# Writing the operand stacks of a full attention to rows nine apart instead of eight neighbours

## The chip, the cores and the metric

The kernel runs on one core of a Trainium2 chip. The metric is the device time of one execution in microseconds (us); of several executions the median counts.

## The reference, cut to what matters

The input x has 4 sequences of 512 tokens with 128 features. Three blocks follow one another: half a windowed transformer of two layers (`_L0_ffn_ref`), a full causal attention (`_L0_attn_ref`), and the windowed transformer again.

```python
x = x + 0.5 * _L0_ffn_ref(_layernorm(x), ...)
x = x + _L0_attn_ref(_layernorm(x), W_attn, b_attn, W_proj, b_proj)
x = x + 0.5 * _L0_ffn_ref(_layernorm(x), ...)
```

The change is in the middle block alone:

```python
qkv = x @ W_attn.T + b_attn                  # 16 heads of 8 dimensions
q, k = q * f, k * f                          # a factor for each position
att = einsum('bhqd,bhkd->bhqk', q, k) / sqrt(8)
att = softmax(where(causal, att, min))
y = einsum('bhqk,bhkd->bhqd', att, v) @ W_proj.T + b_proj
```

## The kernel before, in words

The program is written by hand for each engine, with semaphores between them; the order of each queue is the order in the code. The first and the third part (`layers(0)`, `layers(1)`) run the windowed transformer in a software pipeline of steps over tiles of 128 tokens. Between them TensorE runs `ROUNDS` = 36 rounds of the full attention. A batch has 16 heads, taken two at a time, so eight rounds belong to each of the four batches (b = 0 to 3).

The scores are a bf16 product with the accuracy of three bf16 parts. q and k of a batch (`qkf`, in the memory of `rstd`) are split by ScalarE and GpSimd into three parts each, `partb` (in the memory of `nsq`; semaphores `m_p1`, `m_p2`, `m_p3`). The row of a partition of `partb` is one dimension of one head: partition 16 d + h, 512 tokens of bf16, 1 KB. For the product all nine pairs of parts of the 8 dimensions must lie one below the other along the contraction: 72 rows, each with all 16 heads. These are the stacks `qstb[k]` and `kstb[k]`, two sets, used in turn (k = b % 2), both in `arena`. A copy therefore reads 128 partitions of 1 KB and writes 8 partitions of 16 KB, 128 KB in all. `stack_parts(b)` on SyncE issues 18 of them for a batch: three parts, for each three places in either stack.

Below the 72 rows `qstb` has three more, 72 to 74, for the three parts of the negated row maximum, and `kstb` has ones there. Before, both products (`s_unit`, L801, scores for the maximum; `st_unit`, L815, transposed scores for the exponential) read 96 rows. For `s_unit` the maximum's rows must be zero, so `set_slot` clears `qstb`'s rows 64 to 95 (L1602) and sets `kstb`'s to one (L1603), and a transfer ahead of each batch's copies (L517) clears rows 72 to 74 again, from rows 76 to 78. The later `stack_max(n)` (L508) writes the maxima with three small transfers for every second round.

In each round VectorE takes the row maxima of the five `s_unit` products (`max_unit`, L1469 to L1475). From round 4 on (`LAG`) the same round also has the three `st_unit` products of the pair four rounds earlier, whose exponentials ScalarE takes (L1124, L1127); and slots for the other work of the attention.

What sets the order around the copies: SyncE issues `stack_parts(0)` as soon as the parts of batch 0 are there, in the drain of the first transformer. `stack_parts(1)`, `(2)` and `(3)` stand in its queue ahead of `stack_max(2)`, `(6)` and `(10)`, so behind the maxima of the pair of rounds before, about halfway through the batch before. `s_unit` waits at the first round of a batch (rounds 0, 8, 16, 24) until all of the batch's transfers have landed: `m_stk` at `STACKED` times the batches. Round 0 also waits for `x_ready` 8, the last piece of the residual sum behind the first transformer (VectorE, L1407 and L1409). `partb` is overwritten for the next batch when `m_stk` says that the copies are through.

Of the kernel before, what the change touches and what calls it, by code (L numbers as in the profile page):

```python
# [35 lines left out]
BATCH, SEQ, DIM = 4, 512, 128  # L36
# [7 lines left out]
NH, HD = 16, DIM // 16  # L44
BIG = -1e30
ARENA = 27216

# [62 lines left out]
def macaron(nc, x, W_attn, b_attn, W_proj, b_proj, wqkv, q_scale, k_scale, wo, ln_g, ln_b,  # L112
# [6 lines left out]
    with ctx:  # L119
        def sb(name, shape, dt=F):  # L120
            return ctx.enter_context(nc.sbuf_tensor(name, shape, dt))

        def sem(name):
            return ctx.enter_context(nc.semaphore(name))


        PS = ctx.enter_context(nc.psum_tensor("PS", [128, 8, 512], F))
# [32 lines left out]

        arena = sb("arena", [128, ARENA])
        at = [0]

        def carve(*shape):
            n = int(np.prod(shape))
            v = arena[:, at[0]:at[0] + n]
            at[0] += n
            if len(shape) == 2:
                v = v.rearrange("p (a b) -> p a b", a=shape[0])
            if len(shape) == 3:  # L170
                v = v.rearrange("p (a b c) -> p a b c", a=shape[0], b=shape[1])
            if len(shape) == 4:
                v = v.rearrange("p (a b c d) -> p a b c d", a=shape[0], b=shape[1], c=shape[2])
            return v
# [36 lines left out]
        stacks_0 = carve(2 * NH * SEQ // 2 + V_SLOT)  # L211
        assert at[0] <= ARENA

        def stack(k, i):


            n = NH * SEQ // 2
            return (stacks_0, stacks_1)[k][:, i * n:(i + 1) * n]

        def v_slot(k):  # L220


            return (stacks_0, stacks_1)[k][:, NH * SEQ:]

        def v_heads(k):
            return v_slot(k)[:, 0:TILES * NH * (HD + 1)].rearrange("p (t h d) -> p t h d", t=TILES, h=NH)

        qstb, kstb = ([stack(k, i).bitcast(BF).rearrange("p (h t) -> p h t", h=NH) for k in range(2)]
                      for i in range(2))
        qkf = rstd[:, 1:3, :]  # L230
        partb = nsq[:, 1:4, :].bitcast(BF).rearrange("p i (c t) -> p i c t", c=2)
# [83 lines left out]
        stack_rows = sem("stack_rows")  # L315
# [8 lines left out]
        m_stk = sem("m_stk")  # L324
# [72 lines left out]


        PAIRS, LAG = 8 * BATCH, 4
        STACKED = 16 * (2 * 3 * 3 + 1)  # L400

        def slots(r):

# [39 lines left out]
        def s_units(n):  # L443

            h = 2 * (n % 8)
            return [[(0, h, 3)], [(0, h, 2), (384, h, 0)], [(0, h + 1, 3)],
                    [(0, h + 1, 2), (384, h + 1, 0)], [(0, h, 1), (256, h + 1, 1)]]

        def st_units(n):

            h = 2 * (n % 8)
            return [[(0, 0, h, 0), (1, 0, h, 1), (1, 384, h, 3)],
                    [(2, 0, h + 1, 0), (3, 0, h + 1, 1), (3, 384, h + 1, 3)],
                    [(4, 0, h, 2), (4, 256, h + 1, 2)]]
# [37 lines left out]
        @block.sync  # L492
        def _(sp):
            for dst, src, b in load_x[0::2]:
                sp.dma_start(dst, src).then_inc(x_loaded[b], 16)
            for dst, src in load_first:
                sp.dma_start(dst, src).then_inc(first_loaded, 16)
            for dst, src in load_w1:
                sp.dma_start(dst, src).then_inc(w1_loaded, 16)
            for dst, src in load_rest:  # L500
                sp.dma_start(dst, src).then_inc(rest_loaded, 16)

            def stack_max(n):

                b, g = n // 4, n % 4
                sp.wait_ge(m_m4, n + 1)
                for i in range(3):
                    sp.dma_start(qstb[b % 2][72 + i:73 + i, 4 * g:4 * g + 4, :],  # L508
                                 mpartb[0:16, i, :]).then_inc(max_stacked[g], 16)

            def stack_parts(b):

                k = b % 2
                sp.wait_ge(zeroed, 2 + min(b, 1))
                if b >= 2:
                    sp.wait_ge(m_st, 24 * (b - 1))
                sp.dma_start(stack(k, 0)[72:75, :], stack(k, 0)[76:79, :]).then_inc(m_stk, 16)  # L517
                for i, done in enumerate((m_p1, m_p2, m_p3)):
                    sp.wait_ge(done, b + 1)
                    q, kk = (partb[:, i, c, :] for c in range(2))  # L520
                    for j in range(3):
                        r, s = 24 * i + 8 * j, 24 * j + 8 * i
                        sp.dma_start(kstb[k][s:s + 8, :, :], kk).then_inc(m_stk, 16)
                        sp.dma_start(qstb[k][r:r + 8, :, :], q).then_inc(m_stk, 16)

            def window_values(n):

                j = n % 4
                sp.wait_ge(v_ready, n + 1)
                if n >= 2:  # L530
                    sp.wait_ge(pv_done, n - 1)
                sp.dma_start(vm[0:64, j % 2, :], v_s[0:64, j, :]).then_inc(vm_done[j % 2], 16)
                sp.dma_start(vm[64:128, j % 2, :], v_s[64:128, (j + 3) % 4, :]).then_inc(vm_done[j % 2], 16)

            sp.wait_ge(zeroed, 1)
            for n in range(8 * BATCH):
                window_values(n)
            stack_parts(0)
            for n in range(4 * BATCH):
                b = n // 4 + 1  # L540
                if b < BATCH and n in (2, 6, 10):
                    stack_parts(b)
                stack_max(n)
            sp.wait_ge(m_pv, 4 * BATCH - 4)
            for l in range(LAYERS):
                sp.dma_start(wq_in[:, l, :], wqkv[l]).then_inc(w_again, 16)
            sp.wait_ge(zeroed, 4)
            for n in range(8 * BATCH, 16 * BATCH):
                window_values(n)
            for b in range(BATCH):  # L550
                sp.wait_ge(out_sb, b + 1)
                sp.dma_start(out[b].rearrange("(n p) f -> p n f", p=128),
                             otok[:, b, :].rearrange("p (n f) -> p n f", f=DIM)
                             ).then_inc(stored, 16)
            sp.wait_ge(stored, 16 * BATCH)
# [3 lines left out]
        def _(pe):  # L559
            mm, tr = nc.tensor.matmul, nc.tensor.transpose  # L560
# [230 lines left out]
            def s_unit(n, i):  # L791

                u, k = 5 * n + i, (n // 8) % 2
                if i == 0 and n % 8 == 0:
                    pe.wait_ge(m_stk, STACKED * (n // 8 + 1))
                if u >= 2:
                    pe.wait_ge(m_max, u - 1)
                for col, h, qt in s_units(n)[i]:
                    w = 128 * (qt + 1)
                    o = PS[:, 5 + u % 2, col:col + w]  # L800
                    mm(o, qstb[k][0:96, h, 128 * qt:128 * qt + 128], kstb[k][0:96, h, 0:w],  # L801
                       start=True, stop=False)
                    last = mm(o[:, w - 128:w], identb, mask_qk, start=False, stop=True)  # L803
                last.then_inc(m_s, 1)

            def st_unit(n, i):

                k = (n // 8) % 2
                if i == 0 and n % 2 == 0:
                    pe.wait_ge(max_stacked[n // 2 % 4], 48 * (n // 8 + 1))  # L810
                if n:
                    pe.wait_ge(m_exp, 3 * (n - 1) + i + 1)
                for bank, col, h, kt in st_units(n)[i]:
                    w = SEQ - 128 * kt
                    mm(PS[:, bank, col:col + w], kstb[k][0:96, h, 128 * kt:128 * kt + 128],  # L815
                       qstb[k][0:96, h, 128 * kt:SEQ], start=True, stop=False)
                    last = mm(PS[:, bank, col:col + 128], identb, mask_kq, start=False, stop=True)  # L817
                last.then_inc(m_st, 1)

# [115 lines left out]
        def _(act):  # L935
# [145 lines left out]
            def slot(what, n):  # L1081
# [19 lines left out]
                if what == "k":  # L1101
                    act.wait_ge(m_f, 2 * n + 2)
                    if n:
                        act.wait_ge(m_stk, STACKED * n)
                    A(partb[:, 0, :, :], qkf, ACT.Copy).then_inc(m_p1, 1)
# [435 lines left out]
        def _(pool):  # L1541
            P = nc.gpsimd
# [56 lines left out]

            def set_slot(k):  # L1600

                P.memset(stack(k, 0)[64:96, :], 0.0)  # L1602
                P.memset(kstb[k][64:96, :, :], 1.0).then_inc(stack_rows, 1)  # L1603
                pool.wait_ge(stack_rows, k + 1)
                P.memset(v_slot(k)[:, TILES * NH * (HD + 1):], 0.0)
                P.memset(v_heads(k)[:, :, :, HD:HD + 1], 1.0).then_inc(zeroed, 1)
# [39 lines left out]
            pool.wait_ge(x_ready, 8)  # L1646
            pool.wait_ge(m_p3, 1)
            set_slot(1)
            for b in range(1, BATCH):
                parts(b)  # L1650
# [32 lines left out]
```

## Time and profile before

| | us |
|---|---|
| median of three runs | 1182.56 |
| lowest, highest | 1175.9, 1182.62 |
| the profiled execution | 1172.38 |
| its span in the trace | 1170.3 |
| TensorE busy | 960.2 (82%) |
| VectorE busy | 814.1 (70%) |
| ScalarE busy | 675.5 (58%) |
| GpSimd busy | 450.7 (39%) |

All times in the trace count from the start of the span. TensorE's mean granted clock over the span is 0.931 of full speed. A row of a timeline or of a list of groups names line, engine, operation, output and input tile, and in brackets how long the engine had been idle before it and what released it. PE is TensorE's matrix product, DVE is VectorE, ACT ScalarE, POOL GpSimd, and SPq the queue in which SyncE issues transfers.

### The profile page before, as it was taken

The numbers are of one execution on the slowest core, as the hardware profiler recorded it, in microseconds if no ns is written. First come the engines' busy times: TensorE is split into PE (matmuls) and PEld (weight loads), VectorE is DVE, ScalarE is ACT, GpSimd is POOL, SyncE is SP. The second block draws the span as 40 slices with busy tenths as digits, with TensorE's granted clock in tenths as the row PEclk, the third lists the DMA queues.
The fourth block names the chain that finished last, engine by engine and source line by source line (L and its number), as shares of the span: only waits on it lengthen the run. The fifth ranks groups of instructions, "written<-read, shape, count | busy, mean of one in ns | idle before, by whom it ended". The sixth has DMA issues, their size and how long they took to land. (4 is left out here: it accounts for less than half of the span.)

```text
span 1170.3 us, 23926 instructions
## 1 busy us (share of the span) xinstructions
PE 960.2 (82%) x8487; PEld 663.0 (57%) x8487; DVE 814.1 (70%) x1365; ACT 675.5 (58%) x1839; POOL 450.7 (39%) x357
## 2 busy tenths in 40 slices
PE   6679999999999775383949499689999989999975
PEld 4566767667667452151626255367667676676652
DVE  4797978878788742282838365488779788787852
ACT  3557767667776543041635246467776676677742
POOL 3555536446455713110101000466455354464520
PEclk9789999999999987586979789999999999999997
DMA  6001010101010004323140501001010101010110
GB/s 209 19 19 29 21 24 18 28 20 28 19 27 18 18 12 50 31 29 57 16 70 7 78 4 56 10 19 28 18 27 18 28 19 29 19 27 18 27 28 18
DMA packets 30500, 36.25 MB, mean 31 GB/s; under 512 B 5539, under 2 KB 21203, under 8 KB 30419
## 3 DMA queue, kind: packets, MB, share of 16 engines
q1 hardware_dynamic: 28959, 34.81, 15.0%
q8 instruction: 41, 0.67, 0.3%
q10 hardware_dynamic: 1152, 0.52, 0.2%
q14 instruction: 28, 0.23, 0.1%
q0 software_dynamic: 320, 0.01, 0.0%
HBM read 7.68 MB, written 1.05 MB: 7 GB/s over the span
## 5 line engine op out<-in xcount | busy, mean ns | idle before, releaser
L999 ACT ACTIVATE arena<-PS,arena 128x128 f32<-128x128 f32 x512 | 180.3, 378 | 148.7 <-DVE arena L1253 148.7
L1565 POOL TENSOR_TENSOR arena<-arena,sinT 128x512 f32<-128x512 f32 x128 | 188.3, 1492 | 186.1 <-DVE arena L1210 186.1
L1584 POOL TENSOR_TENSOR arena<-arena 128x1024 f32<-128x1024 f32 x64 | 121.4, 1897 | 70.2 <-DVE arena L1261 70.2
L621 PE MATMUL PS<-arena 128*64 128x128 f32 x1024 | 129.7, 282 | 14.2 <-DVE arena L1245 13.1
L801 PE MATMUL PS<-arena 96*128 96x128 bf16 (+3 forms) x256 | 72.3, 325 | 83.5 <-DMA arena<-nsq 76.9
L621 PEld LDWEIGHTS PS<-arena 128*64 128x64 f32 x1024 | 115.4, 141 | 44.3 <-issue 40.0
L623 PE MATMUL PS<-arena 128*64 128x128 f32 x1024 | 131.0, 283 | 0.0
L1578 POOL TENSOR_TENSOR arena<-arena 128x256 f32<-128x256 f32 x64 | 70.7, 1105 | 142.4 <-DVE arena L1224 138.8
L1124 ACT ACTIVATE arena<-PS 128x1024 f32<-128x1024 f32 x64 | 65.0, 1024 | 90.3 <-PE PS L817 90.1
L623 PEld LDWEIGHTS PS<-arena 128*64 128x64 f32 x1024 | 115.4, 141 | 0.0
L999 ACT ACTIVATION_READ_ACCUMULATOR arena<-PS,arena 128x1 f32 x512 | 110.9, 217 | 0.0
L598 PE MATMUL PS<-C,arena 128*128 128x128 f32 x512 | 70.5, 282 | 37.7 <-POOL arena L1578 31.0
L579 PE MATMUL PS<-wqkv_s,h_in 128*128 128x512 f32 x192 | 89.3, 465 | 11.8 <-DVE h_in L1192 8.1
L1469 DVE TENSOR_REDUCE arena<-PS 128x1 f32<-128x512 f32 x64 | 43.6, 681 | 74.8 <-PE PS L803 74.6
L598 PEld LDWEIGHTS PS<-C,arena 128*128 128x128 f32 x512 | 58.3, 145 | 65.5 <-POOL arena L1578 36.2
L1253 DVE TENSOR_REDUCE arena<-PS 128x4 f32<-128x512 f32 x128 | 84.1, 683 | 15.9 <-PE PS L623 14.6
L1210 DVE TENSOR_TENSOR arena<-PS,arena 128x1024 f32<-128x1024 f32 x64 | 78.3, 1223 | 19.0 <-ACT arena L971 18.7
L1224 DVE TENSOR_TENSOR arena<-arena,cosT 128x1024 f32<-128x1024 f32 x64 | 86.4, 1350 | 0.7
L801 PEld LDWEIGHTS PS<-arena 96*128 96x128 bf16 x256 | 26.4, 103 | 103.7 <-DMA arena<-nsq 53.4
L1198 DVE TENSOR_REDUCE arena<-arena 128x16 f32<-128x1024 f32 x64 | 76.3, 1193 | 9.9 <-ACT arena L953 9.9
L652 PE MATMUL PS<-arena 128*64 128x64 f32 x2048 | 73.7, 225 | 7.8 <-ACT arena L1009 2.8
L581 PE MATMUL PS<-wqkv_s,h_in 128*128 128x512 f32 x192 | 77.8, 405 | 0.0
(155 smaller groups left out, 2238.6 us busy)
## 6 DMA issues: line engine op xcount, KB each, us to landing
arena<-arena SPq DMA_DIRECT2D x128, 128.0 KB, 2.3
arena<-nsq SPq DMA_DIRECT2D x72, 128.0 KB
arena<-in_L_ffn_wqkv_dram SPq DMA_DIRECT2D x4, 768.0 KB, 5.7
out_dram<-arena SPq DMA_DIRECT2D x4, 256.0 KB, 2.3
arena<-constants_dram SPq DMA_DIRECT2D x1, 768.0 KB, 7.0
arena<-arena SPq DMA_DIRECT2D x48, 4.0 KB, 1.7
w_s<-in_L_ffn_w_dram SPq DMA_DIRECT2D x1, 682.0 KB, 7.9
arena<-in_L_attn_x_dram ACTq DMA_DIRECT2D x8, 64.0 KB, 3.2
```

The costliest lines, as they stand in the source:

```text
L579: mm(out, hi, w_hi, start=True, stop=False)
L581: return mm(out, lo, w_hi, start=False, stop=True)
L598: last = tr(tr_ps[:, i * 128:(i + 1) * 128], qr[:, i * 128:(i + 1) * 128], ident)
L621: mm(o[0:64].rearrange("p (a c) -> p a c", a=2), qz[:, h, 0:64], split, start=False, stop=h % 4 == 3)
L623: last = mm(o[64:128], qz[:, h, 64:128], keys, start=False, stop=h % 4 == 3)
L801: mm(o, qstb[k][0:96, h, 128 * qt:128 * qt + 128], kstb[k][0:96, h, 0:w], start=True, stop=False)
L999: last = A(p_s[:, k, h, :], sc_ps[:, h * 128:(h + 1) * 128], ACT.Exp, bias=nmax[:, k, h:h + 1], accum_out=den[:, k, h:h + 1])
L1210: V.tensor_tensor(qn.rearrange("p (g d) -> p g d", d=DH), qk_ps.rearrange("p (g d) -> p g d", d=DH), rn.rearrange("p (g o) -> p g o", o=1) ...
L1224: V.tensor_tensor(rc.rearrange("p (c h d) -> p c h d", c=2, h=HEADS), qn.rearrange("p (c h d) -> p c h d", c=2, h=HEADS), cosT[:, L % 2, j ...
L1253: V.reduce_max(nmax[:, k, h], PS[:, 3 + half, :].rearrange("p (h n) -> p h n", h=4), AX, negate=True).then_inc(max_done if half else maxlo ...
L1565: last = P.tensor_tensor(rs[:, 512 * c:512 * c + 512].rearrange("p (h a d) -> p h a d", h=HEADS, a=2), swapped, sinT[:, L % 2, j, c, :].re ...
L1584: P.tensor_tensor(p_s[:, k, :, :], p_s[:, k, :, :], rden[:, k, :].rearrange("p (h o) -> p h o", o=1).broadcast_to((128, HEADS, 128)), ALU. ...
```

## The change

The copies of part i at place j go to the rows c, c + 9, c + 18, ... c + 63, with c = 3 i + j for q and c = 3 j + i for k, instead of to the eight neighbours from 24 i + 8 j and 24 j + 8 i. The sum over the 72 rows is the same, in another order. `s_unit` reads 72 rows and `st_unit` 75. With that the transfer of zeros ahead of the copies is dropped (`STACKED` goes from 304 to 288), and `set_slot` fills only `kstb`'s rows 64 to 95 with ones, written as 32-bit words that hold two bf16 ones each.

```diff
+TWO_ONES = float(np.array([0x3F803F80], np.uint32).view(np.float32)[0])
-        STACKED = 16 * (2 * 3 * 3 + 1)
+        STACKED = 16 * 2 * 3 * 3
@@ stack_parts(b), SyncE
-                sp.dma_start(stack(k, 0)[72:75, :], stack(k, 0)[76:79, :]).then_inc(m_stk, 16)
                 for i, done in enumerate((m_p1, m_p2, m_p3)):
                     sp.wait_ge(done, b + 1)
-                    q, kk = (partb[:, i, c, :] for c in range(2))
                     for j in range(3):
-                        r, s = 24 * i + 8 * j, 24 * j + 8 * i
-                        sp.dma_start(kstb[k][s:s + 8, :, :], kk).then_inc(m_stk, 16)
-                        sp.dma_start(qstb[k][r:r + 8, :, :], q).then_inc(m_stk, 16)
+                        r, s = slice(3 * i + j, 72, 9), slice(3 * j + i, 72, 9)
+                        sp.dma_start(kstb[k][s, :, :], partb[:, i, 1, :]).then_inc(m_stk, 16)
+                        sp.dma_start(qstb[k][r, :, :], partb[:, i, 0, :]).then_inc(m_stk, 16)
@@ s_unit(n, i), TensorE
-                    mm(o, qstb[k][0:96, h, 128 * qt:128 * qt + 128], kstb[k][0:96, h, 0:w],
+                    mm(o, qstb[k][0:72, h, 128 * qt:128 * qt + 128], kstb[k][0:72, h, 0:w],
@@ st_unit(n, i), TensorE
-                    mm(PS[:, bank, col:col + w], kstb[k][0:96, h, 128 * kt:128 * kt + 128],
-                       qstb[k][0:96, h, 128 * kt:SEQ], start=True, stop=False)
+                    mm(PS[:, bank, col:col + w], kstb[k][0:75, h, 128 * kt:128 * kt + 128],
+                       qstb[k][0:75, h, 128 * kt:SEQ], start=True, stop=False)
@@ set_slot(k), GpSimd
-                P.memset(stack(k, 0)[64:96, :], 0.0)
-                P.memset(kstb[k][64:96, :, :], 1.0).then_inc(stack_rows, 1)
+                P.memset(stack(k, 1)[64:96, :], TWO_ONES).then_inc(stack_rows, 1)
```

## Rows read from the trace of the kernel before

**Rows 1.** The page's 40 slices: tenths busy, and the granted clock in tenths.

```profile
PE   6679999999999775383949499689999989999975
PEclk9789999999999987586979789999999999999997
```

**Rows 2.** Waits, 400 to 760 us: us in total, times, longest.

```profile
PE PS L801 <- DMA arena<-nsq: 76.9, 4, 25.4
```

**Rows 3.** Timeline of all engines, 455 to 487 us: start, us, instruction.

```profile
462.47 0.69 DVE L1409 SCALAR_TENSOR_TENSOR xT<-yT,xT 64x512 f32<-64x512 f32 x1
463.21 3.50 POOL L1602 MEMSET arena<- 32x4096 f32 x1 [15.40 <-DVE xT L1409]
...
485.63 0.58 PE L801 MATMUL PS<-arena 96*128 96x512 bf16 x1 [25.45 <-DMA arena<-nsq]
```

**Rows 4.** Timeline of SyncE's issues, 415 to 680 us.

```profile
442.35 0.71 SPq L523 DMA_DIRECT2D arena<-nsq  x1
443.11 0.61 SPq L524 DMA_DIRECT2D arena<-nsq  x1
...
464.22 2.36 SPq L524 DMA_DIRECT2D arena<-nsq  x1
...
513.63 0.75 SPq L517 DMA_DIRECT2D arena<-arena  x1
...
577.63 0.74 SPq L517 DMA_DIRECT2D arena<-arena  x1
...
640.69 0.74 SPq L517 DMA_DIRECT2D arena<-arena  x1
```

**Rows 5.** Timeline of TensorE at the starts of batches 1, 2 and 3.

```profile
548.63 0.61 PE L801 MATMUL PS<-arena 96*128 96x512 bf16 x1 [18.56 <-DMA arena<-nsq]
...
610.94 0.61 PE L801 MATMUL PS<-arena 96*128 96x512 bf16 x1 [14.17 <-DMA arena<-nsq]
...
674.75 0.61 PE L801 MATMUL PS<-arena 96*128 96x512 bf16 x1 [18.76 <-DMA arena<-nsq]
```

**Rows 6.** Windows: length, PE PEld DVE ACT POOL busy, clock, DMA share, GB/s.

```profile
444.00:444.50 0.50, 0.49 (x2) 0.00 (x0) 0.00 (x0) 0.00 (x0) 0.50 (x1) 1.00 0.48 152
...
446.00:446.50 0.50, 0.31 (x1) 0.30 (x2) 0.00 (x0) 0.13 (x1) 0.50 (x1) 1.00 0.57 51
...
536.00:548.00 12.00, 0.00 (x0) 0.00 (x0) 0.00 (x0) 0.00 (x0) 0.00 (x0) 0.50 0.50 74
...
724.00:727.00 3.00, 2.70 (x26) 1.69 (x24) 0.29 (x1) 2.67 (x4) 0.00 (x0) 1.00 0.80 281
```

**Rows 7.** DMA issues: times, KB each, median us from issue to landing.

```profile
arena<-arena SPq DMA_DIRECT2D x128, 128.0 KB, 2.3
...
arena<-arena SPq DMA_DIRECT2D x48, 4.0 KB, 1.7
...
arena<-arena SPq DMA_DIRECT2D x4, 48.0 KB
```

**Rows 8.** Windows around the restarts and in a wait of batch 3.

```profile
488.00:490.00 2.00, 1.95 (x10) 0.78 (x8) 1.84 (x4) 0.00 (x0) 0.00 (x0) 0.50 0.00 0
...
550.00:552.00 2.00, 2.00 (x12) 1.35 (x11) 0.88 (x4) 1.02 (x1) 0.00 (x0) 0.50 0.00 0
...
554.00:556.00 2.00, 2.00 (x32) 0.73 (x24) 0.51 (x2) 0.14 (x1) 0.00 (x0) 1.00 0.01 2
...
658.00:660.00 2.00, 0.00 (x0) 0.00 (x0) 0.00 (x0) 0.00 (x0) 0.00 (x0) 0.94 0.60 77
```

**Rows 9.** Groups by line and form: busy us, mean ns of one.

```profile
L803 PE MATMUL PS<-cb 128*128 128x128 bf16 x256 | 51.6, 233 | 0.0
...
L801 PE MATMUL PS<-arena 96*128 96x128 bf16 x64 | 15.0, 235 | 0.0
```

**Rows 10.** Timeline of GpSimd in the drain of the first transformer.

```profile
397.21 6.95 POOL L1603 MEMSET arena<- 32x8192 bf16 x1
...
416.54 0.72 POOL L1578 TENSOR_TENSOR arena<-arena 128x256 f32<-128x256 f32 x1 [9.67 <-DVE arena L1224]
```

## The prediction

> **What bounds the kernel now.** I read the page's slices first. TensorE is near 0.9 busy nearly everywhere, with one stretch of holes: in the slices 16 to 23 (one is 29.3 us, so about 440 to 670 us) it falls to 3 or 4 tenths four times, and its granted clock falls with it [rows 1]. That is the full attention, and the changed transfers lie there. Next the list of waits over 400 to 760 us: the score product of L801 waited 76.9 us in four pieces for transfers from `nsq`, which are the copies of `stack_parts` [rows 2]. One piece stands at the start of each batch. So the question of this case is when the last of a batch's 18 copies lands, against when TensorE could start without it.
>
> For batch 0 the timeline gives both. SyncE issued the first copy at 442.35, the product started at 485.63: 43.3 us. Without the wait it could have started when VectorE had finished the last piece of the residual (L1409, 462.47 + 0.69 = 463.16; GpSimd's memset, released by the same signal, starts at 463.21) [rows 3, 4]. That is 20.8 us after the first issue. For batches 1 to 3 I take the first issue, which is that of the zero rows (513.63, 577.63, 640.69 [rows 4]), and the start and the wait of the first product (548.63 after 18.56, 610.94 after 14.17, 674.75 after 18.76 [rows 5]). The stacks were complete 35.0, 33.3 and 34.1 us after the first issue; TensorE had been there after 16.4, 19.1 and 15.3 us. Below I call the time from first issue to landing X; it now is 43, 35, 33, 34.
>
> **What sets X.** Three things could: SyncE's issue, the DMA engines, or where the bytes go. Issue takes 0.61 us, some 0.65 with the gap (443.11 after 442.35 plus 0.71) as long as nothing pushes back; late in the batch it takes 2.36 us, so the queue is full and SyncE is the one that waits [rows 4]. The windows show the queue's side [rows 6]: a share of 0.57 of the engines busy, steadily, but at 51 GB/s, which is 51 / (0.57 x 16) = 5.6 GB/s for one busy engine; while batch 1 waits, 74 GB/s at 0.50, 9.3 for each. The weight reload at 724 us, which writes all 128 partitions, has 281 GB/s at 0.80: 22 for each. The stack's engines are therefore busy but held up. Each copy reads 128 partitions and writes only 8, so I put the hold-up at the destination: eight neighbouring rows.
>
> The Trainium skill bears on this (SBUF — State Buffer, section "Door 1: The DMA port swizzle"): DMA bandwidth depends on how many of 16 ports the partitions reach, four neighbours share one and a distance of 32 comes back to the same one; so eight aligned neighbours reach 2, and rows nine apart reach 8. At that page's ceiling of 435 GB/s for 16, two ports carry 54 GB/s, and batch 0's windows agree with their 51. By it eight ports would carry 218 GB/s, 0.60 us for a copy, so that issue would set the pace and the gain would be the largest that is worked out below.
>
> **The copies, priced.** There is no transfer in this trace to eight spread rows, so I bound it. Lower end: issue alone, 18 x 0.65 = 11.8, plus 1.7 us for a small transfer to land [rows 7]: X = 13.5. Upper end: a copy of the same 128 KB between 64 partitions and 64 lands in 2.3 us, a small one in 1.7 [rows 7], so 0.6 us is its data. The windows cannot show engines per copy, but a share near one half says that about half of the 16 work on the stack; at half the engines 0.6 becomes 1.2 us: X = 18 x 1.2 + 1.7 = 23.3. Nearest to the changed copy is the very first copy of batch 0, from the same rows with the same pieces, with nothing ahead of it: for half a microsecond it ran at 152 GB/s at a share of 0.48 (20 GB/s for each busy engine), before everything settled at 51 [rows 6]. It shows what source and engines can give; that it wrote eight neighbours too speaks against my reading, unless the first bytes only filled a path that then backed up, as the fall to a third at an unchanged share suggests. 131,072 B / 152 GB/s = 0.86 us; X = 18 x 0.86 + 1.7 = 17.2. I take that.
>
> Then the waits. Batch 0: landed 17.2 us after 442.35, at 459.6, before 463.2: saves 485.6 - 463.2 = 22.4. Batch 1: 17.2 against 16.4, a wait of 0.8 left: 18.56 - 0.8 = 17.8. Batch 2: 17.2 against 19.1, none left: 14.2. Batch 3: 17.2 against 15.3, 1.9 left: 16.9. Together 71.3 us. All of it is on the path, since in those stretches VectorE, ScalarE and GpSimd wait for TensorE too (the other engines' columns are zero from 536 to 548 [rows 6]).
>
> **The clock.** After each long wait TensorE restarts at a granted clock of 0.50, its lower level of 1.2 GHz, while busy 2.00 us of 2.00, and is back at 1.00 from 554 us in batch 1 [rows 8]: 5.4 us of full work at half clock after 548.63, which cost half, 2.7. The other two late batches look alike; I count 2.5 each, 7.5. Batch 0's first rounds also start at 0.50 with TensorE 1.95 of 2.00 busy [rows 8], but VectorE is nearly as busy there (1.84) and takes part of the loss: 1.5. A wait of 2 us leaves the clock up: TensorE went idle in batch 3 at 674.75 - 18.76 = 656.0 us, and from 658 to 660 the clock still was 0.94 [rows 5, 8]. Against this I charge 2 us in all for a thing that the long waits gave for free: ScalarE and VectorE emptied their backlog in them, and the restarted rounds ran without waiting for either. Sum: 71.3 + 7.5 + 1.5 - 2 = 78.3.
>
> **The edits that I cost at nothing.** The zero transfer is gone: one issue of 0.75 at the head of each batch; I counted X from the first issue in either kernel, so its 0.75 is inside the saving (in batch 0 it is issued well ahead of them). Its 48 KB go between three rows and three [rows 7]; where they drained ahead of the copies they are in the old X. Fewer rows in the products: a moving row of 128 columns costs 235 ns over 96 rows and 233 over 128 rows [rows 9], so 72 or 75 rows are no cheaper. Two memsets become one, without the 6.95 us of bf16 memset (L1603), twice. In the drain of block 0 it delays GpSimd's rotation, but L1578 behind that waited another 9.67 us for VectorE's L1224 [rows 10]; if that cover were gone it would be 7 us. The second one ends at about 463.21 + 3.5 + 6.95 = 474 us, and its first user, `stack_parts(1)`, comes at 513.63. `stack_max(2)` of each batch is queued on SyncE behind the copies, and gets out earlier with them; its reader, the transposed product of the same round, comes after the stack's own wait, so it neither adds nor saves.
>
> **Rivals.** (a) The sources take over. The copies read 1 KB pieces from 128 partitions with about half the engines; if several engines then get in each other's way at the source, the pace is the 1.2 us of the upper end, X = 23.3. Batch 0 lands at 465.7 and saves 20.0; the waits left are 6.9, 4.2 and 8.0, which save 11.7, 10.0 and 10.8. The clock still falls in at least two of them: 2 back. 54 us in all, 1128. For it: the copies between 64 and 64 partitions of [rows 7], spread on both sides, are not faster than this for one engine. Against it: the first copy's 152 GB/s.
>
> (b) Nothing changes at the destination, and the pace is one of engines: about half of the 16, with 1 KB pieces. Then only the zero transfers are saved, 2 us in each late batch: 1177. The steady 0.57 speaks for it, the first copy's 152 GB/s from the same number of engines against it. A rule of the Trainium skill gives this case (DMA: Bandwidth & Descriptors, "Why a DMA increments its semaphore by 16 and not by 1"): the number of engines is the largest up to 16 that divides the outermost sizes of both sides, so 8 for 128 against 8 partitions. It stays 8 with the rows nine apart; the trace's share near one half agrees.
>
> (c) Slower: the zero transfer was useful. Batch 0's copies started on an idle queue, and X was 43.3; in batches 1 to 3 a zero transfer from three rows ran directly ahead, and X was 33 to 35. If its unequal load on the engines set them out of step, so that they wrote different rows' neighbourhoods at once, taking it away puts all batches at 43.3: 8.3 + 10.0 + 9.2 = 27.5 us more, 1210. It decides only if the spread rows bring nothing themselves, since with a pace under 1.9 us for a copy any step is better than 35 us.
>
> **How the numbers follow.** The profiled execution took 1172.38 us for a span of 1170.3; the three timed runs lie at 1175.9 to 1182.62, median 1182.56. The sum is made against the span, 1170.3 - 78.3 = 1092.0, which is a run of 1094; against the median, 1104. Chances: forecast 0.66, (a) 0.18, (b) 0.09, (c) 0.07. At X = 13.5 all 73.9 us of waiting go, 81 in sum, 1101; a spread of the runs like the present 10 us reaches 1090 from there. The range must take in (a) at 1128 with some more wait: 1088 to 1136. A measurement of this kernel can tell about 1% (12 us) from no change; (b) is inside that. Faster by over 1%: 0.84; within: 0.09; slower: 0.07.
>
> **What the changed profile would show.** The wait of L801 for `nsq` near 3 us in all instead of 76.9; in batch 0 the first product at about 463, released by VectorE; X near 17 in every batch and no longer larger in batch 0; issues of L524 near 0.65 to 0.9 us throughout; windows of the copies at 130 to 150 GB/s with the share still about one half; the clock at 1.00 from 530 us on; L801's duration for 128 columns still near 235 ns. It would be wrong if the windows show 50 to 80 GB/s again (b, c), or if waits of 4 to 8 us stay (a).

## The result and the profile after

The changed kernel takes 1103.03 us (median of 4 runs, 1101.58 to 1108.2), the kernel before 1179.23 us (4 runs, 1170.51 to 1182.62): a ratio of 0.936, with a 95% interval of 0.932 to 0.940. The forecast was 1104 against 1182.56. The profiled execution of the changed kernel is the longest of its four, 1108.2 us with a span of 1105.6; that of the kernel before was one of its shorter ones. So the two spans differ by 64.7 us and the medians by 76.2. Two of the executions behind the experiments, one of the kernel before (1348.25 us) and one of the bridge kernel (1380.7 us), ran in a slow state, with a mean granted clock of 0.69 and 0.64; they count in the medians and ranges of their groups and not in the ratios.

The page's slices of the changed kernel, tenths busy and granted clock, answer to [rows 1]. One slice is now 27.6 us. The four holes are gone; what is left of them is a 6, a 7 and an 8 in the slices 16, 17 and 18, and a clock that is still down there and, to 8 tenths, in the slices 21 and 23.

```profile
PE   6778999989999986789999997789999999999966
PEclk8789999999999998769989899899999999999996
```

Timeline of SyncE's issues and of TensorE at the first product of batches 0, 1, 2, 3 (L800 is the old L801, L522 and L523 are the copies), to be held against [rows 3, 4, 5]:

```profile
439.85 0.73 SPq L522 DMA_DIRECT2D arena<-nsq  x1
440.63 0.62 SPq L523 DMA_DIRECT2D arena<-nsq  x1
...
451.40 0.61 SPq L523 DMA_DIRECT2D arena<-nsq  x1
...
489.15 0.68 SPq L522 DMA_DIRECT2D arena<-nsq  x1
...
539.45 0.68 SPq L522 DMA_DIRECT2D arena<-nsq  x1
...
591.39 0.68 SPq L522 DMA_DIRECT2D arena<-nsq  x1
```

```profile
459.66 0.39 PE L800 MATMUL PS<-arena 72*128 72x512 bf16 x1 [3.03 <-DVE xT L1408]
...
511.32 0.38 PE L800 MATMUL PS<-arena 72*128 72x512 bf16 x1
...
559.82 0.39 PE L800 MATMUL PS<-arena 72*128 72x512 bf16 x1 [1.24 <-DMA arena<-nsq]
...
607.44 0.39 PE L800 MATMUL PS<-arena 72*128 72x512 bf16 x1 [1.15 <-DMA arena<-nsq]
```

Batch 0's product is released by VectorE's residual, batch 1's by nothing, and batches 2 and 3 wait 1.24 and 1.15 us for the copies. The last issue of batch 0 begins 11.6 us after the first and takes 0.61 us: nothing pushes back. Windows of the changed kernel (columns as in [rows 6]), first the copies, with the last traffic of batches 0 and 1:

```profile
441.50:442.00 0.50, 0.45 (x2) 0.00 (x0) 0.02 (x1) 0.00 (x0) 0.48 (x1) 1.00 0.46 141
...
443.00:447.00 4.00, 1.14 (x3) 0.34 (x3) 0.69 (x1) 2.73 (x5) 2.12 (x1) 1.00 0.54 166
447.00:450.00 3.00, 3.00 (x5) 1.21 (x6) 0.00 (x0) 1.44 (x3) 0.00 (x0) 0.67 0.55 183
...
456.50:457.00 0.50, 0.13 (x1) 0.00 (x0) 0.33 (x1) 0.00 (x0) 0.00 (x0) 1.00 0.03 10
457.00:457.50 0.50, 0.00 (x0) 0.00 (x0) 0.49 (x2) 0.00 (x0) 0.00 (x0) 1.00 0.00 0
...
505.00:505.50 0.50, 0.50 (x7) 0.39 (x6) 0.50 (x2) 0.00 (x0) 0.00 (x0) 1.00 0.02 6
505.50:506.00 0.50, 0.50 (x8) 0.48 (x6) 0.45 (x2) 0.45 (x1) 0.00 (x0) 1.00 0.00 0
```

The share of busy engines is what it was, 0.54 against 0.57 [rows 6]. The bytes are three times as many: 166 and 183 GB/s instead of 51. The first copy's 141 is now no exception: all of them go at that pace or a little above it. Counted from the first issue, the stacks are complete after some 17.3 us (traffic ends at about 457.1, 439.85 was the first issue), 16.3 (505.5 - 489.15), 20.4 (559.82 - 539.45) and 16.1 (607.44 - 591.39): X was 43, 35, 33, 34.

Now the clock, in other windows of the same kernel:

```profile
463.00:482.00 19.00, 15.83 (x52) 7.04 (x53) 12.19 (x27) 2.54 (x4) 0.44 (x3) 0.50 0.01 2
...
490.00:503.00 13.00, 13.00 (x82) 7.12 (x80) 6.46 (x16) 4.70 (x5) 0.57 (x1) 0.51 0.51 168
504.00:550.00 46.00, 43.59 (x415) 26.79 (x418) 35.81 (x84) 27.40 (x35) 4.26 (x2) 1.00 0.11 34
560.00:562.00 2.00, 1.85 (x13) 1.12 (x12) 1.29 (x2) 0.41 (x1) 0.00 (x0) 0.67 0.00 0
562.00:568.00 6.00, 6.00 (x39) 2.55 (x41) 3.07 (x9) 1.64 (x2) 0.00 (x0) 0.54 0.01 2
568.00:580.00 12.00, 12.00 (x120) 7.10 (x113) 10.11 (x22) 6.58 (x9) 2.14 (x1) 1.00 0.01 2
...
608.00:614.00 6.00, 5.96 (x35) 3.11 (x39) 3.68 (x10) 2.05 (x2) 0.00 (x0) 0.54 0.01 2
```

TensorE is at half clock for 19 us from 463 and for 13 us from 490, at work in both, and for some 7 us from 561 and again from 608, right behind the starts of batches 2 and 3. What that costs is seen from the time of each batch between its first product and TensorE's arrival at the next one's (for batch 3, to its last transposed product, whose start is the last start of L815 before and L814 after):

```profile
L815 PE MATMUL PS<-arena x256: 219/320/634, 507.8 to 732.0; 96*128 96x512 bf16 x32, 96*128 96x128 bf16 x32, 96*128 96x384 bf16 x32, 96*128 96x256 bf16 x32
```

```profile
L814 PE MATMUL PS<-arena x256: 219/326/634, 483.2 to 665.7; 75*128 75x512 bf16 x32, 75*128 75x128 bf16 x32, 75*128 75x384 bf16 x32, 75*128 75x256 bf16 x32
```

| us | batch 0 | 1 | 2 | 3 |
|---|---|---|---|---|
| idle ahead of the first product, before | 25.45 | 18.56 | 14.17 | 18.76 |
| after | 3.03 | 0 | 1.24 | 1.15 |
| first product to arrival at the next, before | 44.4 | 48.1 | 45.0 | 57.3 |
| after | 51.7 | 47.3 | 46.5 | 58.3 |
| mean granted clock in that time, before | 0.85 | 0.94 | 0.95 | 0.95 |
| after | 0.67 | 1.00 | 0.93 | 0.94 |

The first two rows give 22.4 + 18.6 + 12.9 + 17.6 = 71.5 us. The next two give, unrounded, -7.2 + 0.9 - 1.4 - 1.0 = -8.8: without their waits for copies the rounds took 194.9 us before and 203.6 after. Outside the attention 3.5 us are won ahead of it (the first product could start at 463.2 and now does at 459.66) and 1.6 lost behind. Together 64.6 of the 64.7 us between the spans.

The clocks in the table are those of these windows, first before, then after:

```profile
485.63:530.07 44.44, 37.21 (x251) 19.92 (x251) 33.02 (x73) 17.00 (x22) 4.25 (x2) 0.85 0.19 25
548.63:596.77 48.14, 47.16 (x426) 28.51 (x426) 35.41 (x83) 26.88 (x34) 4.26 (x2) 0.94 0.21 30
610.94:655.99 45.05, 44.82 (x422) 27.74 (x422) 34.52 (x82) 25.14 (x32) 4.26 (x2) 0.95 0.18 23
674.75:732.00 57.25, 55.60 (x545) 33.59 (x546) 35.34 (x89) 32.33 (x41) 2.51 (x1) 0.95 0.08 30
```

```profile
459.66:511.32 51.66, 45.32 (x251) 24.19 (x252) 33.02 (x73) 17.11 (x22) 8.03 (x5) 0.67 0.15 47
511.32:558.58 47.26, 44.85 (x427) 27.39 (x425) 35.81 (x84) 28.09 (x36) 4.26 (x2) 1.00 0.18 52
559.82:606.29 46.47, 46.09 (x422) 27.93 (x422) 35.20 (x83) 25.28 (x33) 4.26 (x2) 0.93 0.16 53
607.44:665.70 58.26, 56.46 (x546) 33.78 (x547) 35.35 (x89) 32.36 (x41) 2.70 (x1) 0.94 0.08 29
```

An estimate of what the clock takes is TensorE's busy time times what the clock is short of 1.00: 5.6 + 2.8 + 2.2 + 2.8 = 13.4 us before and 15.0 + 0 + 3.2 + 3.4 = 21.6 after. That is some 8 of the 8.8 us; in batch 0 VectorE is nearly as busy at times, so it may be somewhat less.

### The profile page after: what moved, and what is told of

It is laid out like the page before. It is cut to its first block and busy times, and to the rows that moved or that the text cites. A ratio compares the mean times of both kernels' runs of the same rounds, so it can differ in the third digit from the quotient of the medians.

```text
span 1105.6 us, 23922 instructions
## 1 busy us (share of the span) xinstructions
PE 970.3 (88%) x8487; PEld 667.3 (60%) x8487; DVE 814.5 (74%) x1365; ACT 675.4 (61%) x1839; POOL 435.6 (39%) x355
## 5 line engine op out<-in xcount | busy, mean ns | idle before, releaser
L620 PEld LDWEIGHTS PS<-arena 128*64 128x64 f32 x1024 | 112.3, 139 | 44.5 <-issue 40.2
L620 PE MATMUL PS<-arena 128*64 128x128 f32 x1024 | 126.4, 277 | 13.8 <-DVE arena L1244 12.2
L622 PE MATMUL PS<-arena 128*64 128x128 f32 x1024 | 127.7, 279 | 0.0
L622 PEld LDWEIGHTS PS<-arena 128*64 128x64 f32 x1024 | 112.2, 139 | 0.0
L1252 DVE TENSOR_REDUCE arena<-PS 128x4 f32<-128x512 f32 x128 | 84.1, 684 | 13.0 <-PE PS L622 11.6
L1123 ACT ACTIVATE arena<-PS 128x1024 f32<-128x1024 f32 x64 | 65.0, 1024 | 43.8 <-PE PS L816 43.5
L800 PE MATMUL PS<-arena 72*128 72x128 bf16 (+3 forms) x256 | 73.9, 332 | 13.1 <-DVE arena L1468 4.1
L579 PE MATMUL PS<-wq_low,h_in 128*128 128x512 f32 x192 | 78.1, 407 | 0.0
L952 ACT ACTIVATE arena<-PS 128x1024 f32<-128x1024 f32 x64 | 66.9, 1045 | 18.4 <-PE PS L580 17.7
```

What stands on the lines that cost most here:

```text
L579: mm(out, hi, w_lo, start=False, stop=False)
L620: mm(o[0:64].rearrange("p (a c) -> p a c", a=2), qz[:, h, 0:64], split, start=False, stop=h % 4 == 3)
L622: last = mm(o[64:128], qz[:, h, 64:128], keys, start=False, stop=h % 4 == 3)
L1252: V.reduce_max(nmax[:, k, h], PS[:, 3 + half, :].rearrange("p (h n) -> p h n", h=4), AX, negate=True).then_inc(max_done if half else maxlo ...
```

## The experiments

The experiments ran in three groups, each on the same chip in turn with the kernel before. Its median was 1180.16 us in group 1 (experiments 1, 2, 4 and 5), 1178.38 in group 2 (experiment 6, double, bridge, unaltered) and 1175.79 in group 3 (experiment 3, bridge and double, bridge, unaltered).

**1. The spread alone.** Theory: the rows that a copy writes set its pace, and the spread brings all. Rival: fewer rows, no zero transfer, one memset carry a part. On the kernel before:

```diff
-                        r, s = 24 * i + 8 * j, 24 * j + 8 * i
-                        sp.dma_start(kstb[k][s:s + 8, :, :], kk).then_inc(m_stk, 16)
-                        sp.dma_start(qstb[k][r:r + 8, :, :], q).then_inc(m_stk, 16)
+                        r, s = slice(3 * i + j, 72, 9), slice(3 * j + i, 72, 9)
+                        sp.dma_start(kstb[k][s, :, :], kk).then_inc(m_stk, 16)
+                        sp.dma_start(qstb[k][r, :, :], q).then_inc(m_stk, 16)
```

> The kernel before with the 18 copies of a batch going to rows nine apart, and nothing else of the change: the zero transfer stays, both products read 96 rows, both memsets stay. Theory (the destination rows set the pace of the copies): X, from the first issue to the last landing, falls from 43 and 33 to 35 us to about 17 to 19, the waits of the score product for the copies fall from 70 us and more to under 8, and the time is within 3 us of the changed kernel, 1103 to 1107. Rival (the rest of the change carries part of it: fewer rows, no zero transfer, one memset): 1115 or more.

Measured: 1107.22 us (1105.88 to 1111.96), ratio 0.942 (0.937 to 0.947). A window of the copies of batch 1 in this kernel:

```profile
497.00:506.00 9.00, 9.00 (x97) 6.04 (x95) 6.42 (x17) 5.08 (x7) 0.00 (x0) 1.00 0.55 173
```

173 GB/s with the zero transfer ahead. The spread carries all of the gain but 3 to 7 us (against the changed kernel's medians of 1103.03, 1104.19 and 1101.43, and by the ratios), and the intervals of the two ratios overlap there. TensorE waits 0.74 and 3.80 us for the copies at batches 1 and 3 in it, a little more than in the changed kernel.

**2. The rest alone.** The changed kernel with neighbours again:

```diff
-                        r, s = slice(3 * i + j, 72, 9), slice(3 * j + i, 72, 9)
+                        r, s = slice(24 * i + 8 * j, 24 * i + 8 * j + 8), slice(24 * j + 8 * i, 24 * j + 8 * i + 8)
```

> The changed kernel with its copies put back to eight neighbouring rows; no zero transfer, 72 and 75 rows, one memset. Theory (destination): the pace stays near 2 us for a copy, 1165 to 1185. Rival (c) of the prediction (the zero transfer set the engines out of step): X is near 43 in all four batches instead of batch 0 alone, 1195 to 1210. If fewer rows gain by themselves: under 1165.

Measured: 1195.91 us (1193.91 to 1197.91), ratio 1.017 (1.011 to 1.022): slower than the kernel before. The first issue and the first product of batch 1, and a window of its wait:

```profile
510.03 0.68 SPq L522 DMA_DIRECT2D arena<-nsq  x1
```

```profile
551.97 0.61 PE L800 MATMUL PS<-arena 72*128 72x512 bf16 x1 [19.61 <-DMA arena<-nsq]
```

```profile
536.00:548.00 12.00, 0.00 (x0) 0.00 (x0) 0.00 (x0) 0.00 (x0) 0.00 (x0) 0.50 0.58 63
```

X is 41.9 us in batch 1 (551.97 - 510.03), and by the same rows 41.9, 38.3 and 41.7 in batches 0, 2 and 3. So all batches now go at about the pace that only batch 0 had, with 63 GB/s where the kernel before had 74 in the same stretch [rows 6]. That is the case which rival (c) described; whether it is the missing zero transfer, and not another part of the change, the next experiment asks.

**3. The zero transfer put back.** The kernel of 2 with one transfer more for each batch:

```diff
-        STACKED = 16 * 2 * 3 * 3
+        STACKED = 16 * (2 * 3 * 3 + 1)
...
+                sp.dma_start(stack(k, 0)[72:75, :], stack(k, 1)[76:79, :]).then_inc(m_stk, 16)
```

> The run with eight neighbouring rows and the rest of the change, but with a 48 KB transfer from three rows to rows 72 to 74 put back ahead of each batch's copies, as in the kernel before (its source is the rows of ones; nobody reads what it writes). Theory (the transfer sets the engines out of step, which helps as long as the rows are neighbours): X is back at 33 to 35 us in batches 1 to 3, 43 in batch 0, and the time at 1176 to 1184, like the kernel before. Rival (fewer rows or the single memset made that run slower than the kernel before): it stays at 1190 to 1198.

Measured: 1176.22 us (12 runs, 1173.26 to 1179.75), ratio 1.000 (0.998 to 1.002). Batch 2 of this kernel (L518 is the zero transfer):

```profile
579.75 0.74 SPq L518 DMA_DIRECT2D arena<-arena  x1
```

```profile
613.28 0.61 PE L801 MATMUL PS<-arena 72*128 72x512 bf16 x1 [14.38 <-DMA arena<-nsq]
```

X is 33.5 us, as in the kernel before (33.3), and 35.3 and 33.7 in batches 1 and 3; batch 0, whose zero transfer has long landed when its copies start, stays at 44.6. So with neighbouring rows the zero transfer was useful: one transfer of 48 KB ahead of the copies, whose bytes nobody needs here, is worth 20 us. Fewer rows and one memset less are worth nothing that can be measured: this kernel has both. That the transfer helps because its three rows keep some engines busy longer than the others, so that they then write different rows, fits all three experiments, but no view separates the engines, so how it helps is argued and not shown.

**4 and 5. Rows eight apart against rows four apart.** If the distance counted, 8 would be nearly as good as 9 and better than 4. The Trainium skill says otherwise (SBUF — State Buffer, "Door 1: The DMA port swizzle"): four neighbours share a port and 32 partitions on it is the same one again, so eight rows with steps of 8 reach four ports, with steps of 4 or 9 eight, and neighbours two. In both kernels the last pair of copies goes to eight neighbours, rows 64 to 71.

```diff
# eight apart
+                        r, s = (slice(c, 64, 8) if c < 8 else slice(64, 72) for c in (3 * i + j, 3 * j + i))
# four apart
+                        r, s = (slice(32 * (c // 4) + c % 4, 32 * (c // 4) + 32, 4) if c < 8 else slice(64, 72)
+                                for c in (3 * i + j, 3 * j + i))
```

> The changed kernel with the eight rows of a copy eight apart (rows c, c+8, ... c+56 for c of 0 to 7; the last pair, c = 8, goes to rows 64 to 71, eight neighbours). Theory of the ports (a distance of 32 comes back to the same one, so four are reached, two engines on each): 16 of the copies take 1.2 us, 128 KB at 110 GB/s, X about 24 to 26, and the time is some 25 to 30 us over the changed kernel: 1125 to 1135. Rival (what counts is that the rows are not neighbours, however they fall): the pace is that of nine apart, 0.8 us, X 18 to 20 with the slower last pair, 1103 to 1110.

> The same with rows four apart within a block of 32 (c, c+4, ... c+28; the last pair again to rows 64 to 71). Theory of the ports: eight are reached, one engine on each, so 16 copies go at 0.8 us, X 18 to 20 (the last pair of neighbours adds 2 to 3 us), 1105 to 1112. Rival (the wider apart, the better): slower than rows eight apart, over 1125.

Measured: eight apart 1139.22 us (1138.51 to 1139.78), ratio 0.968 (0.963 to 0.973); four apart 1109.37 us (1107.98 to 1110.94), ratio 0.943 (0.938 to 0.948). Windows of the copies, first two of the kernel with rows eight apart, then one of that with rows four apart:

```profile
443.00:449.00 6.00, 3.79 (x7) 1.41 (x8) 0.69 (x1) 3.29 (x4) 1.56 (x1) 0.86 0.56 104
497.00:506.00 9.00, 9.00 (x49) 5.56 (x51) 6.17 (x16) 3.97 (x5) 0.00 (x0) 0.50 0.56 109
```

```profile
443.00:449.00 6.00, 3.44 (x6) 1.26 (x7) 0.69 (x1) 3.59 (x5) 1.98 (x1) 0.89 0.52 167
```

Steps of 4 have the pace of steps of 9, steps of 8 two thirds of it: 109 GB/s is 1.20 us for a copy. So it is not the distance but where the rows come to lie. In one line, for about the same share of busy engines, in the windows shown: neighbours 51 to 63 GB/s (74 with a zero transfer directly ahead), steps of 8 104 to 109, steps of 4 and 9 166 to 183. By the same section of the Trainium skill the ports double from one to the next: two, four, eight. From the first to the second the bytes double too; from the second to the third they grow by only 1.6, and stay under the 218 GB/s that the prediction took from the Trainium skill for eight ports. The copies then run at 20 to 21 GB/s for each busy engine (183 / (0.55 x 16)), near the 20 of the very first copy in [rows 6], which would fit a limit of source and engines; that this is what stops them is argued, not shown. My time for steps of 8 was 4 us too low: X came out at 27 to 28 us, not 24 to 26.

**6. Copies a turn earlier.** To take the last two waits of 1.2 us away, and to see whether the clock's fall behind them goes too:

```diff
-                if b < BATCH and n in (2, 6, 10):
+                if b < BATCH and n in (2, 5, 9):
```

> The changed kernel with the copies of batches 2 and 3 issued one turn earlier in SyncE's queue (ahead of the maxima 5 and 9 instead of 6 and 10). It takes away the last waits for the copies, 1.2 us in each of the two batches, and with them the pause ahead of the clock's fall there. Theory A (the short pause brings the clock down for 6.8 us, which costs 3): 5 to 8 us faster than the changed kernel. Theory B (only the wait itself counts): 2 to 3 us faster, the clock falls as before.

Measured: 1120.04 us (1117.86 to 1123.87), 16 us slower than the changed kernel. The waits for the copies are gone, but the maxima 5 and 9 now stand behind them in SyncE's queue, and the transposed products wait for those. Waits, 500 to 660 us, and the first such product on the timeline:

```profile
PEld PS L814 <- DMA arena<-arena: 13.9, 2, 7.7
```

```profile
552.35 0.61 PE L814 MATMUL PS<-arena 75*128 75x512 bf16 x1 [7.38 <-DMA arena<-arena]
```

I had not asked who waits behind the moved copies, and of the clock the experiment says nothing.

**7 to 12. The clock.** The sum had counted on TensorE's clock staying up; it did not. Three kernels add bf16 products whose results are not used. "Bridge": 14 of 512 columns into a free bank, while TensorE waits 3.03 us ahead of round 0. "Double": each score product of rounds 0 to 3 twice. And both. The changed kernel itself ran again in each group.

```diff
# double, in s_unit
+                    if n < 4:
+                        mm(o, qstb[k][0:72, h, 128 * qt:128 * qt + 128], kstb[k][0:72, h, 0:w],
+                           start=True, stop=True)
# bridge, ahead of round 0
+            for _ in range(14):
+                mm(PS[:, 6, :], identb, cb[:, 1:5, :].rearrange("p i n -> p (i n)"), start=True, stop=True)
```

> The changed kernel with each score product of rounds 0 to 3 made twice into the same place (40 and some more bf16 products, about 9 us of TensorE at full clock), so that TensorE is busier where VectorE's maxima are the other limit. Theory A (the lost clock of the first rounds comes from the light work and short pauses of TensorE there): the clock stays at 1.00 in the first rounds, they shrink, and the time is 3 to 8 us below the changed kernel. Theory B (the clock falls on its own schedule and the added products only cost): the same or up to 6 us slower.

> The changed kernel with 14 bf16 products of 512 columns into a free bank (about 3 us) where TensorE waits 3 us for the residual ahead of round 0. Their results are not used. Theory A (that pause is what brings the clock down from about 463 us): rounds 0 to 3 start and stay at 1.00, and the time is 3 to 6 us below the changed kernel. Theory B: no change within 2 us, or up to 1 us slower.

> The changed kernel, unaltered, once more, as the measure for the three others on the same chip: 1100 to 1108. If its profile again shows 0.50 for some 20 us from 463 and again for 13 us from 490, these falls belong to the kernel; if they lie elsewhere, they are chance.

> The changed kernel with both additions: 14 products in the 3 us ahead of round 0, and each score product of rounds 0 to 3 made twice. If the two gains add (4 and 3 us, of which each alone is within the spread), 1095 to 1098, and the clock stays at 1.00 from 450 to 490 us. If TensorE's added work only fills and the falls move elsewhere, 1099 to 1104.

> The bridge alone once more: 1098 to 1101 if its 4 us are real, 1102 to 1106 if they were chance.

> The changed kernel, unaltered, on the same chip as the measure for the two before it: 1101 to 1107.

| kernel | group | median us | ratio to before |
|---|---|---|---|
| double | 2 | 1101.32 | 0.936 (0.931 to 0.941) |
| bridge | 2 | 1099.96 | 0.935 (0.929 to 0.940) |
| unaltered | 2 | 1104.19 | 0.939 (0.935 to 0.944) |
| bridge and double | 3 | 1101.16 | 0.937 (0.933 to 0.940) |
| bridge | 3 | 1100.13 | 0.936 (0.933 to 0.939) |
| unaltered | 3 | 1101.43 | 0.937 (0.934 to 0.940) |

Windows of the unaltered kernel in group 2, then of "bridge and double", whose profiled execution was by far its shortest (1090.67; the others 1096.92 to 1102.88):

```profile
450.00:490.00 40.00, 31.38 (x132) 14.67 (x131) 27.18 (x55) 9.72 (x12) 8.03 (x5) 0.71 0.07 22
490.00:503.00 13.00, 13.00 (x85) 7.11 (x83) 6.32 (x16) 4.50 (x7) 0.00 (x0) 0.55 0.54 178
503.00:560.00 57.00, 52.55 (x482) 32.29 (x481) 41.39 (x96) 34.26 (x46) 4.26 (x2) 1.00 0.15 44
560.00:580.00 20.00, 20.00 (x170) 11.26 (x169) 13.90 (x33) 9.65 (x13) 2.13 (x1) 0.84 0.01 2
```

```profile
450.00:490.00 40.00, 35.26 (x200) 18.16 (x199) 29.71 (x60) 11.47 (x14) 8.02 (x5) 0.91 0.09 26
490.00:503.00 13.00, 12.24 (x113) 7.47 (x111) 8.46 (x21) 7.49 (x10) 0.00 (x0) 1.00 0.50 164
```

Next the same 13 us in the third profile of the unaltered kernel (group 3), what follows batch 2's start in the bridge kernel of group 2, and the rounds of "bridge and double" in two pieces, which leave out a wait of 0.79 us for the copies:

```profile
490.00:503.00 13.00, 13.00 (x85) 7.09 (x83) 6.36 (x16) 4.54 (x7) 0.00 (x0) 0.55 0.54 175
```

```profile
560.00:580.00 20.00, 19.78 (x196) 11.88 (x194) 16.99 (x40) 12.10 (x15) 4.26 (x2) 1.00 0.01 2
```

```profile
458.76:503.02 44.26, 38.77 (x283) 22.09 (x283) 33.05 (x73) 16.98 (x22) 8.02 (x5) 0.92 0.17 55
503.81:649.40 145.59, 140.74 (x1393) 86.78 (x1394) 106.86 (x257) 86.60 (x110) 11.31 (x5) 1.00 0.14 46
```

The unaltered kernel shows its falls in the same places in all three profiles (450 to 490, 490 to 503, behind 560), so these belong to the kernel and not to chance; only the one behind 608 is missing in group 2, where TensorE did not wait for batch 3's copies. But a short wait alone does not bring the fall: in the bridge kernel TensorE waited 1.06 us at batch 2's start (557.43), and the clock stayed at 1.00. The added work raised the clock where it was added (0.71 from 450 to 490 in the unaltered kernel of group 2, 0.80 with double, 0.84 with the bridge in both groups), but from 490 to 503 it was still at 0.53, 0.68 and 0.50 there, and at 1.00 only in the one profile with both.

How much of the rounds' time hangs on the clock shows in the rounds of these profiles without the waits for copies: 203.6 us in the first profile of the unaltered kernel, 200.4 (660.3 - 458.76 - 1.12) and 203.1 (665.5 - 458.78 - 1.75 - 1.89) in those of groups 2 and 3, 194.9 before, and 189.9 (44.26 + 145.59) in the execution of "bridge and double", although it has more products to make. No median shows such a gain: all intervals above overlap, which is a coarse test, as the ratios of a group share the runs of before. The bridge was 4 us ahead of the unaltered kernel in one group, where all its runs but those at 1102.5 and 1380.7 us lay under all of the unaltered kernel's, and 1 us in the other, with the runs mixed. So neither version is a proven gain, and why the clock falls to its lower level from 490 on, in a stretch in which TensorE is busy 13.00 of 13.00 us, stays open.

## Why the prediction was right, and where it was not

- **What bounded the kernel.** Right: the waits of L801 for the copies went from 76.9 us in TensorE's row [rows 2] to 2.4, and the time went with them. Experiment 1 shows that the spread rows do it by themselves.
- **The destination sets the pace, X = 17.2.** Right in the mean (17.3, 16.3, 20.4 and 16.1 us, 17.5 on average). Two terms missed in opposite directions: the copies were a little faster than the 152 GB/s taken from the first one (166 to 183 in the windows, so 13 to 14 us for 18 of them, not 15.5), and what comes on top was 2 to 4 us in batches 0, 1 and 3, not 1.7. Batch 2's 20.4 was not foreseen; one issue in it takes 1.31 us instead of 0.61 and some traffic goes on to the end, and its cause is open.
- **The waits, 71.3 us.** Measured 71.5: 22.4, 18.6, 12.9, 17.6 against 22.4, 17.8, 14.2, 16.9. That the sum agrees to 0.2 us is luck: +0.8, -1.3 and +0.7 cancel. In batch 1 TensorE, at half clock from 490 to 503, came only 22.2 us after the first issue (511.32 - 489.15) and not 16.4, so no X under 22 us would have left a wait.
- **The clock and the refill, +7.0 (7.5 + 1.5 - 2).** This is the step that missed. In the profiled execution the rounds as a whole lost 8.8 us in its place, 16 us off, and it is the clock term: where +9.0 was forecast, the estimate above makes some -8, which leaves under 1 us or so for the refill that was charged with 2. The restart behind a long wait did go where the wait went: batch 1 starts and stays at 1.00, and its rounds are 0.9 us shorter. But in batch 0 the time at the lower clock got longer, 19 and 13 us, and the mean fell from 0.85 to 0.67. I had also read from one wait that a pause of 2 us leaves the clock up; it was at 0.54 from 562 us on, behind a pause of 1.24 us, with TensorE at work in all of the six, and the same came behind the 1.15 us ahead of batch 3. With it the sign given for the changed profile, a clock of 1.00 from 530 us on, failed. Some of the 16 us is the executions that were profiled: that of the kernel before, 1172.38 us, was 3 to 8 us under its medians, and the shortest profile of the changed kernel (group 2, 1100.99 us, span 1098.9) loses 5.5 us in the rounds (194.9 against 200.4). Against the three pairs of medians that stand side by side (76.2, 74.2 and 74.4 us less) all but the 71.5 us of waiting is worth +3 to +5 us, where +7 was forecast. The final time agrees as well as it does, 1104 to 1103, also because the first median of before, 1182.56, was on the high side: with the fourth run it is 1179.23.
- **The edits costed at nothing.** Right for the fewer rows and the memset (experiment 3, ratio 1.000 with both). The form of 128 columns over 72 rows takes 241 ns where the mask's product over 128 rows takes 238, both in the changed kernel.
- **The zero transfer.** I had priced it at nothing beyond its own issue. With the spread rows that holds to within 3 to 7 us, which experiment 1 leaves for all of the rest together; with neighbours it was worth 20 us the other way (experiments 2 and 3).
- **Rivals.** (a), sources at 1.2 us a copy: refuted by 166 to 183 GB/s, that is 0.72 to 0.79 us. It is what steps of 8 have (1.20), but from the destination. (b), a pace of engines alone: refuted in the same windows, the share at 0.54 as before with three times the bytes. (c): that the zero transfer was useful is shown, for neighbouring rows alone, and its point of decision was put rightly, rows that bring nothing themselves; that it works by setting the engines out of step stays argued. Its price of 27.5 us came out at 15.7 (1195.91 - 1180.16).

## What to carry to other kernels

When a transfer's engines are busy and its bytes few (here 5.6 GB/s for each busy one, against 22 elsewhere in the same trace), look at which partitions it writes, not at how many engines or bytes it has; a stack for a contraction may lie in any order of rows, so its order is free to be chosen for the copies. Choose steps that keep the rows off each other's ports (of those tried, 9 and 4 were good, 8 was in between, neighbours the worst). Before a transfer is moved in a queue, ask who waits for what then stands behind it; and do not count a clock that a wait has cost as won back before a trace shows it.

## What the runs showed of the hardware that I had not expected

- Eight destination rows with steps of 8 take 104 to 109 GB/s, with steps of 4 167 GB/s: closer together is faster there.
- A transfer of 48 KB to three rows, directly ahead of 18 copies to neighbouring rows, makes the copies 5 to 8 us faster as a whole (X 41.9, 38.3 and 41.7 in batches 1 to 3 without it, 35.3, 33.5 and 33.7 with it).
- The granted clock was 0.51, 0.55 and 0.55 over 13 us in which TensorE was busy all the time, at the same place in three profiles of the changed kernel.
